# Quarter transposes between attention and output matrix, in two banks of which the values share one

### What is the reference?

```python
def _conv1x1(t, w):                       # t (B, C, H, W)
    return jnp.einsum('bchw,oc->bohw', t, w)

def block(x, wq, wk, wv, wo, bn_gamma, bn_beta, bn_mean, bn_var):
    Q, K, V = _conv1x1(x, wq), _conv1x1(x, wk), _conv1x1(x, wv)
    mid = Q.shape[1]
    scale = mid ** (-0.5)
    def to_win(t):                            # 7 x 7 windows
        t = t.reshape(B, mid, nH, win, nW, win)
        return t.transpose(0, 2, 4, 3, 5, 1).reshape(B * nH * nW, win * win, mid)
    Qw, Kw, Vw = (to_win(Q), to_win(K), to_win(V))
    attn = jax.nn.softmax(jnp.einsum('nqc,nkc->nqk', Qw, Kw) * scale, axis=-1)
    ow = jnp.einsum('nqk,nkc->nqc', attn, Vw)
    ...
    y = _conv1x1(ow, wo)
    inv = bn_gamma / jnp.sqrt(bn_var + BN_EPS)
    return y * inv[None, :, None, None] + (bn_beta - bn_mean * inv)[None, :, None, None]

x = x + block(_gn(x), wq, wk, wv, wo, ...)    # _gn: GroupNorm of 32 groups, no affine part
```

### What was edited?

The two one-bank tiles pt_ps and v_ps become one tile of two banks, tv_ps. A transpose of 128 by 128 becomes four matmuls of 49 by 49 against blocks of the identity, sixteen in a step where there were four; the source's two row halves write the two banks, and the second bank is the one in which the values are written. So the transposes wait for the copy of the values of the same step, and the values wait for the copy of the transposed probabilities of the step before. On TensorE the transposes move from behind the output matrix to a place between attend and output. The order of the instructions on ScalarE and VectorE stays as it was. The diff, cut to its core (the set-up code names the new tile in the same way):

```diff
@@ -134,8 +134,8 @@
 
         qk_ps = ps("qk_ps", [P, 2, 512])
         sc_ps = ps("sc_ps", [P, 2, 512])
-        pt_ps = ps("pt_ps", [P, 512])
-        v_ps = ps("v_ps", [P, 512])
+
+        tv_ps = ps("tv_ps", [P, 2, 512])
         y_ps = [ps(f"y_ps{j}", [P, 512]) for j in range(2)]
 
         w_loaded = sem("w_loaded")
@@ -525,6 +525,7 @@
 
             dve.wait_ge(w_split, 3)
             nc.vector.memset(sc_ps[:, :, :], 0.0).then_inc(sc_cleared, 1)
+            nc.vector.memset(tv_ps[:, :, :], 0.0).then_inc(sc_cleared, 1)
 
             with dve.Fori(1, TG) as g:
                 for j in range(STRIPS):
@@ -605,15 +606,15 @@
                 act.wait_ge(pt_done, OCTETS * g + n + 1)
                 if n >= 2:
                     act.wait_ge(o_done, OCTETS * g + n - 1)
-                nc.scalar.activation(pt[n % 2][:, :, :],
-                                     pt_ps[:, :].rearrange("p (b t) -> p b t", t=PAD)[:, :, 0:TOK],
+                nc.scalar.activation(pt[n % 2][:, :, :].rearrange("p (d c) t -> p c d t", c=2),
+                                     tv_ps[:, :, :].rearrange("p c (d t) -> p c d t", t=P)[:, :, :, 0:TOK],
                                      ACT.Copy).then_inc(pt_copied, 1)
 
             def copy_values(g, n):
                 act.wait_ge(v_done, OCTETS * g + n + 1)
                 if n >= RING:
                     act.wait_ge(o_done, OCTETS * g + n - RING + 1)
-                nc.scalar.activation(vt[n % RING][:, :, :], v_ps[:, :].rearrange("p (b c) -> p b c", c=MID),
+                nc.scalar.activation(vt[n % RING][:, :, :], tv_ps[:, 1, :].rearrange("p (b c) -> p b c", c=MID),
                                      ACT.Copy).then_inc(v_copied, 1)
 
             def copy_attended(g, n):
@@ -679,14 +680,22 @@
                         last = nc.tensor.matmul(out, stat[s], move[m], start=i == 0, stop=i == 2)
                 return last
 
-            def transposes(g, n):
+            def transposes(g, n, end):
                 pe.wait_ge(norm_done, RING * g + n + 1)
-                if n > 0:
+
+                pe.wait_ge(v_copied, RING * g + min(n + VALUE_LEAD - TURN_LEAD + 1, end))
+                if n + VALUE_LEAD - TURN_LEAD >= end:
+
                     pe.wait_ge(pt_copied, RING * g + n)
+                pe.nop(nofuse=True)
                 for d in range(HALF):
-                    last = nc.tensor.transpose(pt_ps[:, d * P:(d + 1) * P],
-                                               pnorm[n % 2][:, 2 * d:2 * d + 2, :].rearrange("p a t -> p (a t)"),
-                                               id_sb[:, :])
+                    h, e = d // 2, d % 2
+                    for a in range(2):
+                        for c in range(2):
+                            rows = slice(PAD * c, PAD * c + TOK)
+                            last = nc.tensor.matmul(tv_ps[PAD * a:PAD * a + TOK, c, P * d:P * d + TOK],
+                                                    pnorm[n % 2][rows, 4 * h + 2 * e + a, 0:TOK], id_sb[rows, rows],
+                                                    start=True, stop=True)
                 last.then_inc(pt_done, 1)
 
             def project(g, n):
@@ -708,12 +717,15 @@
             def values(g, n):
                 if n > 0:
                     pe.wait_ge(v_copied, RING * g + n)
+                if n > VALUE_LEAD - TURN_LEAD:
+
+                    pe.wait_ge(pt_copied, RING * g + n - (VALUE_LEAD - TURN_LEAD))
                 j, w = tile_of(n)
                 for b in range(PAIRS):
                     slot = w + 4 * (b % HALF) + 2 * (b // HALF)
 
                     pair = [[part[j][:, slot + a, :] for part in (xh, xl)] for a in range(2)]
-                    last = split_products([v_ps[PAD * a:PAD * (a + 1), b * MID:(b + 1) * MID] for a in range(2)],
+                    last = split_products([tv_ps[PAD * a:PAD * (a + 1), 1, b * MID:(b + 1) * MID] for a in range(2)],
                                           pair, [(w_hi[2][:, :], w_lo[2][:, :])] * 2)
                 last.then_inc(v_done, 1)
 
@@ -780,10 +792,10 @@
                     scores(g, k + SCORE_LEAD)
                 if there(k + ATTEND_LEAD, end):
                     attend(g, k + ATTEND_LEAD, end)
+                if there(k + TURN_LEAD, end):
+                    transposes(g, k + TURN_LEAD, end)
                 if there(k + OUTPUT_LEAD, end):
                     output(g, k + OUTPUT_LEAD)
-                if there(k + TURN_LEAD, end):
-                    transposes(g, k + TURN_LEAD)
 
             pe.wait_ge(w_loaded, 16 * 10)
             for n, w_sb in enumerate((wq_sb, wk_sb, wv_sb)):
```

More of the change, by code:

```diff
@@ L184, in w_ps @@
         def w_ps(n):
-            return (sc_ps[:, 0, 0:MID], sc_ps[:, 1, 0:MID], v_ps[:, 0:MID])[n]
+            return (sc_ps[:, 0, 0:MID], sc_ps[:, 1, 0:MID], tv_ps[:, 1, 0:MID])[n]
         def strip_of(g):
@@ L496, in _ @@
             link(nc.vector.tensor_reduce(tops[:, 1:2], sc_ps[:, 1, 0:MID], AX.X, ALU.max, apply_absolute_value=True))
-            nc.vector.tensor_reduce(tops[:, 2:3], v_ps[:, 0:MID], AX.X, ALU.max,
+            nc.vector.tensor_reduce(tops[:, 2:3], tv_ps[:, 1, 0:MID], AX.X, ALU.max,
                                     apply_absolute_value=True).then_inc(tops_ready, 1)
@@ L500, in _ @@
             dve.wait_ge(tops_turned, 1)
-            link(nc.vector.tensor_reduce(top[:, :], pt_ps[0:3, 0:P], AX.X, ALU.max))
+            link(nc.vector.tensor_reduce(top[:, :], tv_ps[0:3, 0, 0:P], AX.X, ALU.max))
             link(nc.vector.tensor_scalar(top[:, :], top[:, :], 1.0 / AMAX_RANGE, AMAX_RANGE, ALU.max, ALU.min))
@@ L794, in _ @@
             pe.wait_ge(tops_ready, 1)
-            nc.tensor.transpose(pt_ps[0:3, 0:P], tops[:, :], id_sb[:, :]).then_inc(tops_turned, 1)
+            nc.tensor.transpose(tv_ps[0:3, 0, 0:P], tops[:, :], id_sb[:, :]).then_inc(tops_turned, 1)
             pe.wait_ge(powers_ready, 1)
@@ L801, in _ @@
             pe.wait_ge(w_split, 3)
-            pe.wait_ge(sc_cleared, 1)
+            pe.wait_ge(sc_cleared, 2)
             for k in range(-XN_LEAD, 0):
```

### What does the profiler show before the change?

The page is one execution under the profiler, slowest core; times in us unless marked ns, Lnnn a source line. Parts: engine busy times, 40 slices in busy tenths (PEclk is TensorE's granted clock), DMA queues, the critical chain, the costliest instruction groups (busy, mean ns, idle before and its releaser), DMA issues.

```text
span 2340.3 us, 172213 instructions
## 1 busy us (share of the span) xinstructions
PE 2192.8 (94%) x73735; PEld 1744.1 (75%) x73735; DVE 1977.9 (85%) x4342; ACT 1886.7 (81%) x3077; POOL 1661.7 (71%) x1546
## 2 busy tenths in 40 slices
PE   0399999999999999999999999999999999999998
PEld 0278777777778777777877887778877788777886
DVE  8878898888988889888898888888888888877666
ACT  0388878888788887788878888888878888788886
POOL 1367777777677776677767777777767777777775
PEclk9999999999999999999999999999999999999999
DMA  9657777677677776677767777677777777455552
GB/s 346 263 210 285 284 267 278 260 288 288 254 282 275 284 285 260 257 289 288 284 252 282 285 283 286 260 262 285 283 268 278 270 284 285 179 193 192 192 191 111
DMA packets 110782, 611.30 MB, mean 261 GB/s; under 512 B 13088, under 2 KB 13408, under 8 KB 110688
## 3 DMA queue, kind: packets, MB, share of 16 engines
q1 hardware_dynamic: 110688, 610.42, 69.7%
HBM read 404.85 MB, written 205.52 MB: 261 GB/s over the span
## 4 chain that ended last, share of the span: by engine, by line
PE 84%; issue 8%; POOL 4%; DVE 3%; ACT 1%; SPq 0%; DVEq 0%; POOLq 0%; ACTq 0%; DMA 0%
PE qk_ps L679 23%; PE v_ps L679 15%; PE y_ps L765 13%; PE pt_ps L687 12%; PE qk_ps L749 11%; PE sc_ps L731 10%; POOL xl L279 2%; DVE moments L376 1%; POOL xh L285 1%; POOL pnorm L292 0%; DVE stats L474 0%; ACT qk L597 0%; ACT prob L601 0%; DVE os L427 0%; ACT ot L624 0%
## 5 line engine op out<-in xcount | busy, mean ns | idle before, releaser
L292 POOL TENSOR_TENSOR pnorm<-prob,rinv 128x392 f32<-128x392 f32 x512 | 432.2, 844 | 588.7 <-DVE rinv L416 588.7
L279 POOL TENSOR_TENSOR xl<-xn,xh 128x784 f16<-128x784 f32 x512 | 835.8, 1632 | 0.6
L427 DVE SCALAR_TENSOR_TENSOR os<-y_ps,bias,xs 128x392 f32<-128x392 f32 x1024 | 628.5, 614 | 12.4 <-PE y_ps L765 9.7
L365 DVE BATCH_NORM_STATS2 stats<-st 128x392 f32 (+1 forms) x992 | 543.5, 557 | 4.0 <-DMA st<-x_dram 3.7
L588 ACT ACTIVATE xn<-xs,gn 128x784 f32<-128x784 f32 x428 | 466.6, 1091 | 63.1 <-issue 63.1
L624 ACT ACTIVATE ot<-qk_ps 128x392 f32<-128x392 f32 x512 | 271.0, 529 | 289.9 <-PE qk_ps L749 289.9
L285 POOL CAST xh<-xn 128x784 f16<-128x784 f32 x512 | 438.9, 857 | 78.8 <-ACT xn L588 78.8
L397 DVE TENSOR_REDUCE smax<-sc_ps 128x8 f32<-128x392 f32 x512 | 289.1, 565 | 207.6 <-PE sc_ps L731 193.8
L765 PE MATMUL y_ps<-ot,woT 64*64 64x196 f32 x8192 | 461.6, 334 | 2.6 <-DVE os L427 1.8
L597 ACT ACTIVATE qk<-qk_ps 128x784 f32<-128x784 f32 x512 | 421.5, 823 | 34.1 <-PE qk_ps L679 19.2
L679 PE MATMUL v_ps<-w_hi,xl 128*64 128x64 f16 x8192 | 444.2, 196 | 0.0
(11 more groups left out here) (78 smaller groups left out, 3150.2 us busy)
## 6 DMA issues: line engine op xcount, KB each, us to landing
xs<-x_dram SPq DMA_DIRECT2D x256, 784.0 KB, 5.4
out_dram<-os SPq DMA_DIRECT2D x256, 784.0 KB, 3.7
st<-x_dram SPq DMA_DIRECT2D x248, 784.0 KB, 6.7
id_sb<-ident_dram SPq DMA_DIRECT2D x1, 64.0 KB, 4.0
wo_sb<-wo_dram SPq DMA_DIRECT2D x2, 32.0 KB, 3.5
wq_sb<-wq_dram SPq DMA_DIRECT2D x1, 32.0 KB, 5.4
wk_sb<-wk_dram SPq DMA_DIRECT2D x1, 32.0 KB, 5.0
wv_sb<-wv_dram SPq DMA_DIRECT2D x1, 32.0 KB, 4.5
```

The lines of the kernel that those rows point to most:

```text
L279: nc.gpsimd.tensor_tensor(slots(xl[j], w), windows(xn[j], w), slots(xh[j], w), ALU.subtract).then_inc(xl_ready, 1)
L292: nc.gpsimd.tensor_tensor(pnorm[n % 2][:, :, 0:TOK], prob[n % 2][:, :, :], rinv[n % 2][:, :].unsqueeze(2).to_broadcast([P, PAIRS, TOK]), A ...
L365: ins = nc.vector.bn_stats(stats[:, strip, c, :], st[slot][:, c * QCOL:(c + 1) * QCOL])
L427: nc.vector.scalar_tensor_tensor(po, y_ps[h][:, 0:QCOL].rearrange("p (i c) -> p i c", i=WIN), bias[:, :], px, ALU.add, ALU.add).then_inc(y ...
```

### How fast was the old version?

| what | value |
| --- | --- |
| time, median of 3 runs (lowest to highest) | 2344.66 us (2344.26 to 2345.48) |
| the profiled execution's own time | 2342.14 us |
| its span | 2340.3 us |
| TensorE matmul busy | 2192.8 us, 94% of the span |
| VectorE busy | 1977.9 us, 85% |
| ScalarE busy | 1886.7 us, 81% |
| GpSimd busy | 1661.7 us, 71% |
| granted TensorE clock, mean | 0.989 |
| chain that ended last, share of TensorE | 84% |

### Did it help?

The kernel now needs 8.4% more time.

| kernel | time, median | ratio to before |
| --- | --- | --- |
| before (4 runs) | 2344.46 us | |
| after (4 runs) | 2541.72 us | 1.0843, 95% interval 1.0825 to 1.0862 |

The changed kernel is slower by 197.3 us (2541.72 - 2344.46). Its profiled execution has a span of 2541.0 us, against 2340.3 us.

A forecast was written before the change was run, and what follows sets the result against it. The old kernel was taken as paced by TensorE at 4.21 us an octet, the changed one by a ring of 4.52 + 0.1 = 4.62 us; 0.41 us times 512 is 210 us, 2345 + 210 = 2555 us, range 2490 to 2620.

The forecast's parts named there:

- The new ring: Loop from attended matmuls through ScalarE's copies, values and scores back to attended matmuls; claimed 4.62 us an octet, against 4.21.
- The 0.1 us: Estimate added to the 4.52 us read from the old timeline, for handover to TensorE and a copy reading two banks.
- 0.41 us times 512 octets: Whole-kernel loss from an octet of 4.62 us against 4.21: 210 us, added to 2345 us.
- The quarter transposes would save TensorE 0.15 us an octet: On TensorE, sixteen quarter transposes take 0.43 us instead of 0.58; some 75 us over 512 octets, lost in the values' wait.
- The transposes' own new waits: Moved transposes wait for the values' copy and normalised probabilities; these should come just about in time in a longer step.
- paced by TensorE: Old kernel: TensorE, almost without gaps, sets the 4.21 us octet; its gains count in full only while no other cycle is longer.
- The other side: ScalarE's chain moves earlier, the values' wait is nearly met, TensorE keeps its 0.15 us: about 2275 us; chance of faster 0.07.

### Why was the prediction right in direction and size, and which terms were off?

The main cause of the slower time, 197.3 us in all, is one new wait. The values of an octet may not overwrite their bank before ScalarE has copied the transposed probabilities out of it, and that copy is the last item of ScalarE's step. This closes a ring: attended matmuls, ScalarE's attended copy, normalising, exponentials, copy of the probabilities, values, scores, attended matmuls. It takes 4.63 us an octet, against 4.21 us before. Adding this wait alone to the old kernel, with nothing else of the change, gave 2525.27 us and 4.63 us an octet. Letting ScalarE make this copy earlier, with everything else of the change kept, gave 2363.80 us, although the same new order of ScalarE saved only 18.8 us in an old kernel with the transposes moved and no such wait.

The Trainium skill bears on why the wait cannot simply be dropped. Its page PSUM — Partial Sum Buffer, section "PSUM bank collisions raise a hardware error", says that accesses of two engines to one bank have to be separated unless they are in different groups of 32 partitions. No run here shows a collision, since every kernel orders these accesses.

Point by point:

- The new ring would set the octet. Right. It was put at 4.62 us: 4.52 us read from the old timeline, plus an estimated 0.1 us for the handover to TensorE and for a copy from two banks. The trace shows 4.63 us.
- The 0.1 us had no row behind it, and it was attributed in part wrongly. The copy from two banks takes 487 ns on average, against 484 ns from one bank, so it costs nothing visible. The handover alone takes 0.15 us, from the end of the copy at 1007.54 to the values at 1007.69. The stages that were read as 4.52 us measured 4.48 (0.80 + 2.40 + 0.88 + 0.40), so a handover put too low and stages put a little too high made up for each other: that the sum came out within 0.01 us is in part luck.
- 0.41 us times 512 octets was to give 210 us. Measured were 197.3 us. The old kernel was not at 4.21 us in every octet: its mean distance between attended copies is 4.35 us (median 4.21), that of the new one 4.73 us (median 4.63). The means differ by 0.38 us, and 511 times 0.38 is 194 us.
- The quarter transposes would save TensorE 0.15 us an octet. The direction is right and the size too small: 0.58 us became 0.39 us, 0.19 us less. It is lost in the wait, as forecast; TensorE stood idle for 210.1 us before the values, where it had been idle for 0.2.
- The transposes' own new waits would come just in time. Right for the time: idle time of TensorE ahead of them is 11.8 us in the whole run. They do follow the normalised probabilities closely, 0.14 us behind their end, but what that holds them up is lost in TensorE's later wait before the values. This holds only because the ring makes the octet so long. In the old kernel, with the transposes moved ahead of the output matrix and no ring, the octet became 4.43 us: in most octets they waited for the normalised probabilities, and even where they did not, they started 0.61 us behind the attended matmuls, where the output matrix had started after 0.47.
- The old kernel was paced by TensorE, so that a saving there would count as long as no other loop was longer. This is incomplete, though nothing in the forecast time hung on it: another loop was just as long. In the old trace ScalarE has a loop of the same 4.21 us: from the attended copy (1004.14) it works without idle time until its copy of queries and keys ends (1007.27), the attended matmuls start 0.26 us behind that (1007.53), and the next attended copy 0.82 us behind them (1008.35). The transposes are not in this loop, so making them shorter could not shorten the octet while it stayed.
- The other side, about 2275 us if the copy came in time because the transposes stand earlier, was mis-sized and had the wrong reason. The copy could not come earlier by that: it waited for the transposes only 3.7 us in the whole run of the old kernel and 2.8 us in the changed one, and otherwise for its place behind ScalarE's other work. And with the copy brought in time by a new order of ScalarE the kernel took 2363.80 us, not 2275. In that kernel's trace ScalarE's loop, and the path from scores through VectorE and GpSimd to the transposes, which spans two octets, are both at about 4.25 us. Which of these two ends last is open.

### What carries over to other kernels?

Before two stages share a PSUM bank, follow the new wait round: from the stage that now waits, through everything that depends on it, back to the copy that releases it, in the order in which each engine takes its queue. If this closes a loop within one step, the sum of its durations is a floor for the step, whatever the busy shares are. Here it could be summed from a few starts in the old timeline, and moving the releasing copy ahead in its engine's queue took most of the loss back without touching the shared bank. Look for the other loops in the same way before counting on a saving: here TensorE was 94% busy, and a loop through ScalarE, 81% busy, was just as long.

### What did the runs show that was not expected?

- A high TensorE busy share hides short waits. In the old kernel with nothing changed but the transposes moved ahead of the output matrix, TensorE was busy 197.78 us of the stretch from 1000 to 1200 us, more than the 195.85 us before the move, but with 6418 matmuls instead of 6640, at an octet of 4.43 us instead of 4.21. The records of matmuls overlap (those of the projections last 0.34 us and start 0.17 us apart), so a delay of some 0.1 us before the next shows no idle time; the distance between starts does show it.
- Sixteen quarter transposes of 49 by 49, for which the second operand is a block of the identity, take 0.39 us together, against 0.58 us for four of 128 by 128, although the profile counts 32 matmuls for them in an octet where it counted 4. The two row halves write two banks. By the Trainium skill, TensorEngine Tiling (Array Packing), section "Gotcha 1: PSUM Pressure", different row tiles write to different banks and may not access the same bank at once; no run here tried a version in one bank.
